# The expert part of a one-core network kernel: other DMA issuers, 128-row lots, fetches ahead of stores, and a wait per expert

**Trace summary.** How to read it: one execution, slowest core, us unless ns; L and a number is a source line. 1 busy time by engine, 2 the same in 40 slices (tenths; PEclk the granted TensorE clock), 3 DMA queues, 4 the chain that set the end, 5 groups by cost and what they waited for, 6 DMA issues and landing times. The chain is left out here.

```text
span 2445.9 us, 22381 instructions
## 1 busy us (share of the span) xinstructions
PE 1814.8 (74%) x6500; PEld 1146.5 (47%) x6501; DVE 1534.2 (63%) x1487; ACT 1160.9 (47%) x2473; POOL 1399.5 (57%) x727
## 2 busy tenths in 40 slices
PE   6676766686662588888878117988889998998876
PEld 4444443454331555555555105555555555555533
DVE  1278877787881422222222123899999899989994
ACT  0488777877770011111111004666566666666640
POOL 0377776778760011111111004999899999989990
PEclk9789887888785598898899556999899999999986
DMA  3212111111207400000000122223122232222211
GB/s 131 95 60 71 51 64 65 70 59 59 84 8 187 111 17 18 18 18 18 16 19 14 39 62 80 81 93 106 72 100 80 85 105 80 80 80 85 106 49 30
DMA packets 49093, 163.02 MB, mean 67 GB/s; under 512 B 7198, under 2 KB 17898, under 8 KB 49034
## 3 DMA queue, kind: packets, MB, share of 16 engines
q1 hardware_dynamic: 40762, 150.02, 18.5%
q0 software_dynamic: 4224, 8.66, 1.2%
q10 hardware_dynamic: 4048, 3.64, 0.5%
HBM read 151.60 MB, written 10.69 MB: 66 GB/s over the span
## 5 line engine op out<-in xcount | busy, mean ns | idle before, releaser
L379 POOL TENSOR_TENSOR c_val<-c_dx,c_rows 128x888 f32<-128x888 f32 x256 | 541.1, 2141 | 3.8 <-POOL c_dx L369 2.7
L451 PE MATMUL c_ps_y<-c_val,ident 128*128 128x444 f32 x1024 | 422.9, 559 | 20.2 <-DVE c_val L761 17.1
L756 DVE TENSOR_TENSOR_SCAN c_dec<-c_dec,c_val 128x888 f32<-128x888 f32 x192 | 385.0, 2005 | 57.2 <-ACT c_dec L678 49.2
L1518 DVE TENSOR_TENSOR_SCAN a_dec<-a_dec,a_val 128x888 f32<-128x888 f32 x128 | 257.5, 2011 | 79.6 <-ACT a_dec L1369 70.0
L451 PEld LDWEIGHTS c_ps_y<-c_val,ident 128*128 128x128 f32 x1024 | 198.9, 198 | 202.2 <-issue 159.8
L1048 POOL TENSOR_TENSOR a_val<-a_dx,a_rows 128x888 f32<-128x888 f32 x128 | 275.1, 2159 | 18.0 <-PE a_ps_y L1111 17.3
L1111 PE MATMUL a_ps_y<-a_val,a_half_id 128*128 128x444 f32 x512 | 246.9, 628 | 49.3 <-DVE a_val L1530 43.1
L1928 POOL DMA_INDIRECT y_rows<-e_y,b_target x44 | 43.5, 988 | 396.7 <-DVE e_y L2051 396.7
L1369 ACT ACTIVATE a_dec<-a_delta,a_m_a 128x288 f32<-128x288 f32 x384 | 172.2, 491 | 126.3 <-DVE a_dec L1448 125.7
L1053 POOL TENSOR_TENSOR a_val<-a_val,a_rows 128x888 f32<-128x888 f32 x80 | 164.9, 2062 | 116.1 <-DVE a_val L1525 115.2
L384 POOL TENSOR_TENSOR c_val<-c_val,c_rows 128x888 f32<-128x888 f32 x64 | 181.2, 2832 | 62.1 <-DVE c_val L756 62.1
(11 more groups left out here) (267 smaller groups left out, 3002.9 us busy)
## 6 DMA issues: line engine op xcount, KB each, us to landing
c_rows<-rows SPq DMA_DIRECT2D x128, 592.0 KB, 5.0
a_rows<-rows SPq DMA_DIRECT2D x64, 592.0 KB, 4.1
a_ratio<-in_x SPq DMA_DIRECT2D x8, 864.0 KB, 4.5
b_w_gate<-in_w_gate SPq DMA_DIRECT2D x8, 576.0 KB, 27.6
b_w_up<-in_w_up SPq DMA_DIRECT2D x8, 576.0 KB, 28.2
b_w_down<-in_w_down SPq DMA_DIRECT2D x8, 576.0 KB, 29.3
g_got<-y_rows SPq DMA_DIRECT2D x8, 444.0 KB
z_scratch<-a_behind_z SPq DMA_DIRECT2D x8, 222.0 KB, 4.3
```

The costliest lines, as they stand in the source:

```text
L379: g.tensor_tensor(val[n % VALS][:, :, :], dx[x.buf][:, :, :], row(n, 0), ALU.mult).then_inc(s_val, 1)
L451: m = mm(ps_y[:, h, 0:YB], ident[:, :], v[:, h * YB:(h + 1) * YB], start=lead, stop=last)
L756: v_.tensor_tensor_scan(out, d, v, 0.0, ALU.mult, ALU.add).then_inc(s_scan, 1)
L1518: v_.tensor_tensor_scan(d, d, flat(val[n % VALS][:, :, :]), 0.0, ALU.mult, ALU.add).then_inc(s_scan, 1)
```

**Timings so far.**

| | before |
|---|---|
| median of 3 runs | 2440.56 us (2429.68 to 2443.58) |
| the profiled execution: its time | 2447.75 us |
| the profiled execution: its span | 2445.9 us |
| routing, 747.55 to the first tile's matmul at 858.13 | 110.6 us |
| tiles, 858.13 to the last `y` at 1350.01 | 491.9 us |
| gathering, first load issued at 1360.33, last add over at 1440.70 | 80.4 us |
| mean granted TensorE clock 740 to 850 / 850 to 900 / 900 to 950 / 1350 to 1400 | 0.51 / 0.85 / 0.97 / 0.53 |
| DMA 747 to 812, weights on their way: rate, moved | 236 GB/s, 15.33 MB |
| TensorE busy over the whole span | 74% |

**Task.**

```python
xf = x.reshape(N, Dv)
logits = (xf @ router_w.T).astype(jnp.float32)
top_logits, top_idx = jax.lax.top_k(logits, K)            # K = 2 of E = 8
top_w = jax.nn.softmax(top_logits, axis=-1).astype(x.dtype)
out = jnp.zeros_like(xf)
for e in range(E):
    w_e = jnp.sum(top_w * (top_idx == e), axis=-1)
    h = jax.nn.silu(xf @ Wg[e].T) * (xf @ Wu[e].T)        # 192 -> 768
    out = out + h @ Wd[e].T * w_e[:, None]                # 768 -> 192
```

**Patch.** Loads and stores of `z` move from ScalarE's queue to SyncE's and are interleaved with the weight loads. Chunks of 8 x 37 tokens in groups of 74 become lots of 512 tokens (4 of 512, one of 320) in groups of 128, for the rows written and for the rows gathered. The exponential on ScalarE is taken ahead of all row copies. In the tile stage GpSimd issues the fetch of tile k+2 before the store of tile k-2, where it was k. The row of zeros goes; unused slots read the last token. Weights count on three semaphores; SyncE adds them up to a count of experts that have come, and each tile waits until its own expert is in that count.

```diff
@@ -994,8 +992,6 @@
                     f_store(f)
                     for g in range(ROW_GROUPS):
                         f_rows(f, g)
-                    sp.wait_ge(s_zero, N_ZERO)
-                    sp.dma_start(t["z_rows"][TOKENS:, :], zero_row[0:1, :]).then_inc(s_clear, 16)
 
                 def main(self, x, tail, front):
                     if front is not None:
@@ -1618,8 +1612,11 @@
             nc.sbuf_tensor("b_w_gate", [DP, EXPERTS, DH, HID], F32) as w_gate,
             nc.sbuf_tensor("b_w_up", [DP, EXPERTS, DH, HID], F32) as w_up,
             nc.sbuf_tensor("b_w_down", [128, EXPERTS, HK, D], F32) as w_down,
-            nc.semaphore("b_s_w") as s_w,
+            nc.semaphore("b_s_w0") as s_w0,
+            nc.semaphore("b_s_w1") as s_w1,
+            nc.semaphore("b_s_w2") as s_w2,
         ):
+            s_w = [s_w0, s_w1, s_w2]
             route_stage(nc, t, route_all, ident, tile_expert, source, target, weight, w_gate, w_up, w_down, s_w)
             tile_stage(nc, t, ident, tile_expert, source, target, weight, w_gate, w_up, w_down, s_w)
         gather_stage(nc, t, h_all, ident)
@@ -1672,8 +1669,8 @@
         slot_f = sb("slot_f", [TP, GROUPS, 2], F32)
         past = sb("past", [1, TILES, EXPERTS], F32)
         which = sb("which", [1, TILES], F32)
-        zc = [sb(f"zc{i}", [DP, DH, CT], F32) for i in range(2)]
-        zt = [sb(f"zt{i}", [TP, TG, D], F32) for i in range(2)]
+        zc = [sb(f"zc{i}", [DP, DH, 4 * SLOTS], F32) for i in range(2)]
+        zt = [sb(f"zt{i}", [SLOTS, 4, D], F32) for i in range(2)]
         ps_zt = [pb(f"ps_zt{i}", [128, 2, BANK], F32) for i in range(2)]
         ps_rank = pb("ps_rank", [128, BANK], F32)
         ps_tot = pb("ps_tot", [128, BANK], F32)
@@ -1688,18 +1685,50 @@
         s_tr = sem("s_tr")
         s_zt = sem("s_zt")
         s_zr = [sem(f"s_zr{i}") for i in range(2)]
-        s_hot = sem("s_hot")
         s_map = sem("s_map")
         block = ctx.enter_context(nc.Block())
         PARTS = GROUPS * 2 // PART
 
+        def lot(c):
+            at, n = LOTS[c]
+            whole = n // SLOTS * SLOTS
+            return [(at, whole, 0, SLOTS)] + ([(at + whole, n - whole, whole // SLOTS, n - whole)] if n > whole else [])
+
+        def zr_done(c):
+            return sum(16 * len(lot(k)) for k in range(c % 2, c + 1, 2))
+
         @block.sync
         def _(sp):
+            def load_z(c):
+                at, n = LOTS[c]
+                sp.dma_start(zc[c % 2][:, :, 0:n], t["z_scratch"][:, :, at:at + n]).then_inc(s_zc[c % 2], 16)
+
+            def store_z(c):
+                for at, n, q, p in lot(c):
+                    sp.dma_start(t["z_rows"][at:at + n, :].rearrange("(q p) d -> p q d", p=p),
+                                 zt[c % 2][0:p, q:q + n // p, :]).then_inc(s_zr[c % 2], 16)
+
+            def load_w(i):
+                e, k = i // 3, i % 3
+                tile, dram = ((w_gate, t["w_gate"]), (w_up, t["w_up"]), (w_down, t["w_down"]))[k]
+                sp.dma_start(tile[:, e, :, :], dram[e]).then_inc(s_w[min(e // 2, 2)], 16)
+
+            load_z(0)
+            load_z(1)
             for tile, name in ((below, "below"), (steps_t, "steps"), (codes, "codes"), (spare, "spare")):
                 sp.dma_start(tile[...], t[name]).then_inc(s_const, 16)
-            for e in range(EXPERTS):
-                for tile, dram in ((w_gate, t["w_gate"]), (w_up, t["w_up"]), (w_down, t["w_down"])):
-                    sp.dma_start(tile[:, e, :, :], dram[e]).then_inc(s_w, 16)
+            for c in range(len(LOTS)):
+                load_w(2 * c)
+                if c + 2 < len(LOTS):
+                    sp.wait_ge(s_tr, c + 1)
+                    load_z(c + 2)
+                load_w(2 * c + 1)
+                sp.wait_ge(s_zt, c + 1)
+                store_z(c)
+            for i in range(2 * len(LOTS), 3 * EXPERTS):
+                load_w(i)
+            for c in (len(LOTS) - 2, len(LOTS) - 1):
+                sp.wait_ge(s_zr[c % 2], zr_done(c))
 
         @block.gpsimd
         def _(pool):
@@ -1806,38 +1837,26 @@
             step(v_.scalar_tensor_tensor(target_f[:, :], unused[:, :], -1.0, code, ALU.add, ALU.add))
             step(v_.tensor_copy(target[:, :], target_f[:, :]))
             step(v_.tensor_scalar(source[:, :], target[:, :], 1, None, ALU.logical_shift_right))
-            step(v_.tensor_scalar(source[:, :], source[:, :], TOKENS, None, ALU.min))
+            step(v_.tensor_scalar(source[:, :], source[:, :], TOKENS - 1, None, ALU.min))
             step(v_.tensor_copy(weight[:, :], ps_map[:, TILES:2 * TILES]))
 
         @block.scalar
         def _(act):
             a = nc.scalar.activation
 
-            def load_z(c):
-                act.dma_start(zc[c % 2][:, :, :], t["z_scratch"][:, :, c * CT:(c + 1) * CT]).then_inc(s_zc[c % 2], 16)
-
             def rows(c):
                 act.wait_ge(s_tr, c + 1)
                 if c > 1:
-                    act.wait_ge(s_zr[c % 2], c // 2 * 16)
-                a(zt[c % 2][:, :, :].rearrange("p (b q) d -> p b (q d)", b=2), ps_zt[c % 2][0:TP, :, 0:TG // 2 * D],
-                  ACT.Copy).then_inc(s_zt, 1)
-                if c + 2 < CHUNKS:
-                    load_z(c + 2)
-                act.wait_ge(s_zt, c + 1)
-                act.dma_start(t["z_rows"][c * CT:(c + 1) * CT, :].rearrange("(q p) d -> p q d", p=TP),
-                              zt[c % 2][:, :, :]).then_inc(s_zr[c % 2], 16)
-
-            load_z(0)
-            load_z(1)
-            rows(0)
-            rows(1)
+                    act.wait_ge(s_zr[c % 2], zr_done(c - 2))
+                n = -(-LOTS[c][1] // SLOTS)
+                for at, w in ((0, min(n, 2)), (2, n - 2)):
+                    m = a(zt[c % 2][:, at:at + w, :].rearrange("p q d -> p (q d)"), ps_zt[c % 2][:, at // 2, 0:w * D], ACT.Copy)
+                m.then_inc(s_zt, 1)
+
             act.wait_ge(s_r, HIT_STEPS + 1)
             a(ex[:, :], gap[:, :], ACT.Exp).then_inc(s_ex, 1)
-            for c in range(2, CHUNKS):
+            for c in range(len(LOTS)):
                 rows(c)
-            for i in range(2):
-                act.wait_ge(s_zr[i], CHUNKS // 2 * 16)
 
         @block.tensor
         def _(pe):
@@ -1847,33 +1866,37 @@
                 pe.wait_ge(s_zc[c % 2], c // 2 * 16 + 16)
                 if c > 1:
                     pe.wait_ge(s_zt, c - 1)
-                for q in range(TG):
+                for q in range(-(-LOTS[c][1] // SLOTS)):
+                    n = min(SLOTS, LOTS[c][1] - q * SLOTS)
                     for m_ in range(DH):
                         at = (q % 2) * D + m_ * DP
-                        m = nc.tensor.transpose(ps_zt[c % 2][0:TP, q // 2, at:at + DP], zc[c % 2][:, m_, q * TP:(q + 1) * TP],
+                        m = nc.tensor.transpose(ps_zt[c % 2][0:n, q // 2, at:at + DP], zc[c % 2][:, m_, q * SLOTS:q * SLOTS + n],
                                                 ident[0:DP, 0:DP])
                 m.then_inc(s_tr, 1)
 
             def place(i):
-                pe.wait_ge(s_hot, i + 1)
+                pe.wait_ge(s_r, SLOT_STEPS + 4 * (i + 1))
                 for n in range(PART):
                     m = mm(ps_map[:, 0:2 * TILES], is_row[i % 2][:, n, :], is_tile[i % 2][:, n, :],
                            start=(i == 0 and n == 0), stop=(i == PARTS - 1 and n == PART - 1))
                 m.then_inc(s_map, 1)
 
             rows(0)
-            rows(1)
             pe.wait_ge(s_const, 64)
             pe.wait_ge(s_r, HIT_STEPS)
             rhs = hit[:, :, :].rearrange("p g e -> p (g e)")
             mm(ps_rank[0:TP, 0:GROUPS * EXPERTS], below[:, :], rhs, start=True, stop=True).then_inc(s_count, 1)
             mm(ps_tot[0:TP, 0:GROUPS * EXPERTS], ones[:, :], rhs, start=True, stop=True).then_inc(s_count, 1)
+            rows(1)
             rows(2)
+            place(0)
+            place(1)
             rows(3)
-            for i in range(PARTS):
+            place(2)
+            place(3)
+            rows(4)
+            for i in range(4, PARTS):
                 place(i)
-                if i % 2 == 0 and 4 + i // 2 < CHUNKS:
-                    rows(4 + i // 2)
 
 
 def tile_stage(nc, t, ident, tile_expert, source, target, weight, w_gate, w_up, w_down, s_w):
@@ -1915,6 +1939,12 @@
         block = ctx.enter_context(nc.Block())
         PAIRS = TILES // 2
 
+        @block.sync
+        def _(sp):
+            for i, n in enumerate((2, 2, EXPERTS - 4)):
+                sp.wait_ge(s_w[i], n * 3 * 16)
+                sp.sem_inc(s_ready, n)
+
         @block.gpsimd
         def _(pool):
             def fetch(k):
@@ -1930,10 +1960,11 @@
 
             fetch(0)
             fetch(1)
-            for k in range(TILES):
+            for k in range(TILES + 2):
                 if k + 2 < TILES:
                     fetch(k + 2)
-                spread(k)
+                if k > 1:
+                    spread(k - 2)
             for i in range(2):
```

(73 more changed lines are left out.)

**Predicted.** Three stretches of the expert part lie on the path one after another, each limited by something other than work. Gains 45 + 124 + 56 = 225, less a few us of contention, give about 2218 us, range 2185 to 2260.

**Effect.** New time over old: 0.9011, so faster.

The changed kernel took 2198.24 us in the median of 4 runs (2196.05 to 2198.72) against 2441.4 us (2429.68 to 2443.58) on the same chip: a ratio of 0.9011, with a 95% interval of 0.8982 to 0.904. The profiled execution spans 2194.3 us after 2445.9 us, 251.6 us less, and the trace says where they went. These two executions lie further apart than the medians (243.2 us): the one before is 6.4 us slower than its median, the one after 2.2 us faster.

| stretch | before, us | after, us | difference |
|---|---|---|---|
| up to the routing's first issue | 747.55 | 744.72 | -2.8 |
| routing, to the first gate matmul of the first tile | 110.6 | 62.9 | -47.7 |
| tiles, to the last copy of `y` | 491.9 | 356.6 | -135.3 |
| from there to the first load of gathering | 10.3 | 10.3 | 0.0 |
| gathering | 80.4 | 15.6 | -64.8 |

The account below looks back on a forecast made before the run.

Parts of the forecast that it names:

- 45 us in routing: Routing before the tiles: DMA issues move from ScalarE to SyncE, ending DVE's 38.37 us idle; gain about 45 us.
- 124 in the tiles: Tile stage: fetches ahead of stores remove TensorE's wait for rows, about 491 us to 367; gain 124 us.
- 56 in gathering: Gathering: loads on 128 partitions in five lots use all engines, 79.6 us to 24; gain 56 us.
- A tile at 7.99 us: Tile stage: one tile takes 7.99 us where TensorE need not wait for a fetch; 44 make 352 us.
- The clock: Tile stage: granted clock 0.91 in short dips; 352 us at full clock, nearer 385 if dips stay; 367 taken.
- full clock: Tile stage: 44 tiles of 7.99 us with no clock dips, 352 us.
- dips stay: Tile stage: the short dips of the granted clock, 0.91 over most of the stage, remain; nearer 385 us.
- The few us for early fetches under the weights: First tiles: weights of later experts land near 822, under the first tiles, and cost early fetches some us.
- The wait per expert: Tile stage: the new waits on weights should never bind after the first experts.
- The slower side: Tile stage: weight loads come too late, TensorE waits tile after tile at low clock; 2460 us, slower by over 0.5% 0.02.

**Why the prediction was right, and where its terms were off.**

The forecast was 2218 us in a range of 2185 to 2260, with gains of 45 us in routing, 124 in the tiles and 56 in gathering. Measured were 2198.24 us, and 47.7, 135.3 and 64.8 by the trace. The mechanisms of the tiles and of gathering were the right ones, each with a term sized too small. In routing the size was right and the reason given for it only partly, which is in part luck.

**The main cause is the order of fetch and store in the tile stage.** Before, GpSimd could fetch the rows of a tile only after it had stored an earlier tile's result, and that result came at the end of a tile's work. TensorE stood 89.0 us idle for those rows. With the stores lagging behind the fetches as the only change to the kernel before, the stage took 355.9 us instead of 491.9; with the old order put back in the changed kernel, 500.0 instead of 356.6. That is 136 of the 251.6 us between the two traces: 89 us of waits and 46 us of the low clock that came with them.

**A tile at 7.99 us: exact.** The forecast read it from two matmuls of the kernel before that nothing separated by a wait. 44 of them are 351.6 us, the stage took 356.6; the rest is the start, at a clock of 0.67 up to 818 us, and the tail.

**The clock: the term that was mis-sized in the tiles.** The forecast laid 352 us (full clock) beside 385 (dips stay) and took 367. The dips went altogether: the stage's 0.91 became 0.99, with only its first 10 us low, worth 46.2 us of busy time with the same 1582 matmul records. The dips followed the waits, and a hedge between the two cases priced them as if they might be independent. That they are not independent is shown: with the waits filled by 12 useless transposes a tile, the old order ran at 0.99 and 41.2 us faster, for more work. The 385 was low as well: with the dips, TensorE was busy for 401.5 us. The Trainium skill, "TensorE: Matmul & The Clock Gate", section "What's actually happening", says that the default state is throttled and that activity releases the throttle. The run with the filling agrees with that rule: useless work was enough to raise the clock from 0.90 to 0.99.

**Gathering: the rate was mis-sized.** The forecast took 24 us, with the 236 GB/s of the weight loads. The loads onto 128 partitions moved 378 GB/s, which makes 9.6 us of the transfer that was put at 15; start and tail, allowed 9 us, took the other 6 of the stage's 15.6. That the row count was the cause is shown: with loads onto 74 partitions put back, gathering took 80.4 us at 12.3% of 16 engines, with five buffers in place of four. The Trainium skill, "DMA: Bandwidth & Descriptors", section "Why a DMA increments its semaphore by 16 and not by 1", says that a copy is spread over the largest number of engines, up to 16, that divides its slowest dimension on both sides. For 74 rows that is 2; the measured 12.4% of 16 engines before agrees.

**Routing: right in sum, by errors that cancel, and for a reason that holds in part.** Placements were to end 48 us sooner and ended 49.7 us sooner, counted from the start of routing. The first fetch followed them 2.6 us later instead of 6.1, which the forecast did not have. The few us for early fetches under the weights were 5.5. The forecast put the stall down to ScalarE's slow issues and the gain to their move to SyncE. The stall was there (one issue of 30.87 us ahead of the exponential), but the change also takes the exponential ahead of everything. With ScalarE issuing again, in lots of 128 rows and behind that exponential, routing took 74.0 us for 62.9, held up by stores that landed late and not by slow issues. So 11.1 of the 47.7 us need the move; the rest came with the lots, the early exponential and the order on TensorE, not separated.

**The wait per expert, which the forecast said would not bind: right, and it is worth little.** TensorE never waited on it. With all weights awaited first, the first tile started about 10 us later and the net was about 8 us by the trace, within the scatter of whole times (2199.64 to 2212.74 us in four executions).

**The slower side** (weights too late, tile after tile) did not show: the weights had landed near 817 us, about when the first tile of 44 ended.

**What to carry to other kernels.**

Where one in-order engine issues both the loads that feed a loop and the stores that drain it, put each load as soon as its buffer is free and let the stores lag: stores lagging two tiles further behind took 28% off a stage here. Price a wait of TensorE above its own length; here 89 us of waits brought 46 us of low clock with them, and two stretches of the same trace, with and without the wait, gave the true time per tile. Look at the share of the DMA engines before the bytes: gathering stood at 12% of 16 engines with nothing else to do, and loads onto 128 rows in place of 74 were worth 65 us.

**What the runs showed of the hardware that was not expected.**

- Waits of 0.9 us a tile left the clock at 0.99; waits averaging 2.2 us a tile (89.7 us in 41) brought it to 0.90. Between the two nothing was tried.
- The time of the kernel before followed its mean clock: seven executions on one chip ran from 2428.12 us at 0.851 to 2452.56 us at 0.842. The changed kernel, on its chip, stayed within 2.7 us in four; with all weights awaited first, on the chip of the seven, it spread over 13.1 us in four, so the steadiness may be the chip's.
- With the sixteen DMA engines busy over 90% of the time, the gathering moved 378 GB/s and the weight loads with the moves of z 245 GB/s (share 0.92). Why is open.
- An issue of a DMA by ScalarE took 30.87 us in the kernel before while weights filled the queues and its own stores went out in 74-row groups, and at most 0.68 us with 128-row lots among the same weights. That the row count is the reason is argued, not shown.
